# An extra first pass of PE's loop that branches over every lot, in a mixture-of-experts convolution

## The chip, the cores and the metric

One core of one Trainium2 chip runs the kernel, in float32. The metric is the time of one execution on the device, in microseconds. An engine is called PE (TensorE; PEld for its weight loads), DVE (VectorE), ACT (ScalarE), POOL (GpSimd) and SP (SyncE, which here issues DMAs only). PE is a pair: an instruction stream that holds waits, branches and register operations, and the array that executes weight loads and matmuls.

## The reference

The input x has 32 images of 32 channels and 32x32 pixels. Each channel of an image is normalised, the image is padded to 40x40, and cut into 5x5 patches of 10x10 pixels that overlap by two. Each patch is given to one of eight experts, a 3x3 convolution with bias and ReLU, chosen by a small linear gate; the result, times the gate's probability, is put back in place and added to x.

```python
patched = patchify(x, PS)                      # (32*25, 32, 10, 10)
feat = patched.mean(axis=(2, 3))
logits = feat @ Wg + bg
probs = jax.nn.softmax(logits, axis=-1)
routing = jax.nn.one_hot(jnp.argmax(logits, axis=-1), E, dtype=probs.dtype) * probs
...
combined = jnp.einsum('ne,encij->ncij', routing, outs)   # outs: relu(conv3x3 + bias) of each expert
...
x = x + _L0_conv_ref(_gn(x), ...)
```

## The kernel before

The images go in 8 groups of 4 (`GROUPS`, `GI`). A group has 100 patches, 25 for an image (`NP`), which run in 5 lots of 5 (`LOT`, `LOTS`). PE runs only the chosen expert for a patch: its weights are copied into `WS` beforehand, by an index that comes from the gate.

What each group goes through:
- DVE computes the statistics; ACT normalises the group into `XN` (L435), and ACT or DVE cuts it into windows `WIND`, which ACT writes to DRAM (`windows`, L478; for group 0 in two parts, L454 and L457).
- DVE computes the gate sums (`gate`, ending in `GATE`, L304); PE makes the logits of them (L524, `logits`); DVE chooses the expert (`routing`, from L309) and the probability (L322); PE's `picks` (L530, L532) turn these into indices; DVE's `selection` stores them (L331), and ACT (L465) and POOL (L231) copy the weights of each lot into `WS` by these indices.
- SP reads the windows back into `XG` with channels on the partitions (`read_upper`, L179; for the first two lots of group 0 `read_first`, L138), and two shifts of `XG` into itself (`shift`, L148) make the rows of the other two kernel taps. Lots are loaded in three parts: lots 0 and 1, lots 2 and 3, lot 4 (`PART`).
- PE's `conv` (L542) runs 12 matmuls for a patch position, 60 for a lot; in float32 each shows as two pairs of weight load and matmul in the trace. DVE transposes, weighs and adds, and SP stores.

What sets the order is written by hand. On SP, while turn g+1 of PE's loop runs: `read_upper(g+1, 0)` (waits for the first two lots of the turn before, L175), loads and a store, `shift(g+1, 0)`, `read_upper(g+1, 1)` and `(g+1, 2)` (each waits for the lots whose place it overwrites), then `shift(g+1, 1)` and `(g+1, 2)`. On DVE, ahead of its loop: routing and probability of group 0, the copy of group 1's windows (L382), selection 0, gate 1, statistics 2, routing and probability 1.

On PE, ahead of its loop stand the first `logits` (group 0), the first `picks`, the second `logits` (group 1) and the waits for the first data. Then one loop in hardware (`Fori`, L555) runs eight turns of one body: five lots, `picks` of the next group after lot 1, and `logits` of the group after that after lot 4. Each lot first waits for its weights (`act_copied`, `pool_copied`), a free bank and, for lots 0, 2 and 4, its data (`lower_loaded`). The loop's body is 305 matmul instructions long, 610 pairs in the trace.

Of the kernel before, what the change touches and what calls it, by code (L numbers as in the profile page):

```python
# [10 lines left out]
GI, GROUPS = 4, B // 4  # L11
# [8 lines left out]
LOT, LOTS = NB, NP // NB  # L20
# [18 lines left out]
PART = (0, 2, 4, LOTS)  # L39
SPLITS = len(PART) - 1  # L40
UPPERS = 16 * GI
LOWERS = 16 * (TAPS - 1)
FIRSTS = 16 * TAPS * GI - LOWERS
# [10 lines left out]
def build(nc, x, wgs, wtab, ones, consts, out):  # L54
# [3 lines left out]
    with ExitStack() as ctx:  # L58
# [6 lines left out]
        def sem(name):  # L65
            return ctx.enter_context(nc.semaphore(name))
# [33 lines left out]
        table_loaded, small_loaded, ones_loaded = sem("table_loaded"), sem("small_loaded"), sem("ones_loaded")  # L100
# [7 lines left out]
        first_gates_ready, gate_ready = sem("first_gates_ready"), sem("gate_ready")  # L108
        below_max, exp_done = sem("below_max"), sem("exp_done")
        first_pick_ready, pick_ready = sem("first_pick_ready"), sem("pick_ready")  # L110
        pick_done, index_ready = sem("pick_done"), sem("index_ready")
        own_ready, spread_ready = sem("own_ready"), sem("spread_ready")
        act_copied = [sem(f"act_copied{lot}") for lot in range(LOTS)]
        pool_copied = [sem(f"pool_copied{lot}") for lot in range(LOTS)]
        first_loaded = sem("first_loaded")
        upper_loaded = [sem(f"upper_loaded{part}") for part in range(SPLITS)]
        lower_loaded = [sem(f"lower_loaded{part}") for part in range(SPLITS)]
        conv_done = sem("conv_done")
        bank_free = [sem(f"bank_free{lot}") for lot in range(LOTS)]
# [400 lines left out]
        @block.tensor  # L520
        def _(pe):
            def logits():
                for i in range(SEG):
                    last = nc.tensor.matmul(logit_bank[0:GN, 0:E], CONST[:, C_HOME + GN * i:C_HOME + GN * (i + 1)],  # L524
                                            GATE[:, E * i:E * (i + 1)], start=i == 0, stop=i == SEG - 1)
                last.then_inc(logits_done, 1)

            def picks():
                for i in range(SEG):
                    nc.tensor.matmul(pick_bank[:, i:i + 1], CONST[0:GN, C_OWN + 128 * i:C_OWN + 128 * (i + 1)],  # L530
                                     PROB[0:GN], start=True, stop=True)
                nc.tensor.matmul(pick_bank[0:1, 8:8 + INDICES], LPICK[0:GN], CONST[0:GN, C_PAIR:C_PAIR + INDICES],  # L532
                                 start=True, stop=True).then_inc(pick_done, 1)

            def conv(n):
                lot = n // LOT
                for kx in range(TAPS):
                    for b in range(GI):
                        o = conv_bank[lot][b * C:(b + 1) * C, n % LOT * PIX:(n % LOT + 1) * PIX]
                        taps = bass.AP(XG, (b * NP + n) * PATCH + kx, [[KEPT, KP], [WIN, PS], [1, PS]])  # L540
                        column = (b % 2) * NW + kx * C
                        last = nc.tensor.matmul(o, WS[:, lot, n % LOT * 2 + b // 2, column:column + C], taps,  # L542
                                                start=kx == 0, stop=kx == TAPS - 1)
                return last

            pe.wait_ge(small_loaded, 16 * 2)
            pe.wait_ge(first_gates_ready, 1)
            logits()
            pe.wait_ge(first_pick_ready, 1)
            picks()  # L550
            pe.wait_ge(first_gates_ready, 2)
            logits()
            pe.wait_ge(ones_loaded, 16)
            pe.wait_ge(first_loaded, FIRSTS)
            with nc.tensor.Fori(1, GROUPS + 1) as turn:  # L555
                for lot in range(LOTS):
                    if lot in PART:
                        pe.wait_ge(lower_loaded[PART.index(lot)], turn * LOWERS)
                    pe.wait_ge(act_copied[lot], turn)
                    pe.wait_ge(pool_copied[lot], turn)  # L560
                    pe.wait_ge(bank_free[lot], turn)
                    for n in range(lot * LOT, (lot + 1) * LOT):
                        last = conv(n)
                    last.then_inc(conv_done, 1)
                    if lot == 1:
                        pe.wait_ge(pick_ready, turn)
                        pe.wait_ge(own_ready, turn)
                        picks()
                    if lot == LOTS - 1:
                        pe.wait_ge(gate_ready, turn)  # L570
                        logits()


def constants(bg):
# [59 lines left out]
```

## Time and profile before

| | before |
|---|---|
| median of 3 runs | 187.47 us (186.75 to 198.9) |
| span of the profiled execution | 183.0 us |
| PE busy | 101.4 us (55%) |
| PEld busy | 96.8 us (53%) |
| DVE busy | 120.7 us (66%) |
| ACT busy | 89.5 us (49%) |
| POOL busy | 76.3 us (42%) |
| chain that ended last | DMA 44%, PE 29%, SP's issues 14%, issue 5%, DVE 4%, ACT 2% |

For the profiled execution the page states its span, from the first to the last instruction; the time of a run holds what lies around it too. No engine is busy for the whole span. The chain that ended last says at each step what released the next; "issue" is time in which an engine waited for nothing that the profile shows. Queues named "instruction" carry the engines' code. The word "page" below is the profile's page.

### The profile page before, as it was taken

The page shows a single profiled execution, that of the slowest core. Times are in us where ns is not written, and L with a number is a line of the kernel's source. Part 1 is how long each engine was busy: PE and PEld are TensorE (multiplying, and loading weights), DVE is VectorE, ACT ScalarE, POOL GpSimd, SP SyncE. Part 2 cuts the span into 40 slices and gives each one's busy share as a digit, 9 for nine tenths or more (in the row PEclk, how much of TensorE's full clock was granted, in tenths as well). Part 3 has the DMA queues.
Part 4 walks back from the last instruction along what each step waited for, and adds up shares of the span by engine and source line. Part 5 has one row for each costly group of instructions (what it writes and reads, how often), then busy time and mean ns, then how long its engine had stood idle before and what let it go on. Part 6 is the DMA issues. An engine that isn't in the chain of part 4 may idle for free.

```text
span 183.0 us, 11466 instructions
## 1 busy us (share of the span) xinstructions
PE 101.4 (55%) x4894; PEld 96.8 (53%) x4894; DVE 120.7 (66%) x271; ACT 89.5 (49%) x253; POOL 76.3 (42%) x236
## 2 busy tenths in 40 slices
PE   0002166483599308970699119950996089849930
PEld 0002166473598308960698019940985089749930
DVE  4897972292189575985499187856699139591274
ACT  2585046762793448352864459145834451750000
POOL 0860257653602537065604481164504392776000
PEclk9999999879579855996579855995699859965995
DMA  6993999979479996999799997999899779798503
GB/s 208 355 393 150 223 365 306 319 231 359 102 265 377 309 333 178 416 261 386 191 402 297 278 321 270 382 220 393 243 381 326 251 182 329 255 268 274 220 0 115
DMA packets 40689, 50.93 MB, mean 278 GB/s; under 512 B 31040, under 2 KB 33216, under 8 KB 39744
## 3 DMA queue, kind: packets, MB, share of 16 engines
q1 hardware_dynamic: 37360, 39.89, 68.5%
q10 hardware_dynamic: 3312, 10.86, 16.6%
q8 instruction: 5, 0.08, 0.2%
q14 instruction: 12, 0.10, 0.2%
HBM read 17.32 MB, written 14.43 MB: 174 GB/s over the span
## 4 chain that ended last, share of the span: by engine, by line
DMA 44%; PE 29%; SPq 14%; issue 5%; DVE 4%; ACT 2%; DVEq 0%; ACTq 0%
PE conv_bank L542 29%; DMA XG<-windows 20%; DMA XG<-XG 19%; SPq L179 9%; DMA windows<-WIND 3%; SPq L148 2%; SPq L138 2%; DMA XT<-x 2%; DVE BLK L346 1%; ACT WIND L455 1%; DVE STATS L274 1%; ACT XN L435 1%; DVE BLK L350 1%; DVE XT L356 1%; ACT WIND L452 1%
## 5 line engine op out<-in xcount | busy, mean ns | idle before, releaser
L542 PE MATMUL conv_bank<-XG,WS 128*32 128x64 f32 x4800 | 89.1, 246 | 47.8 <-DMA XG<-XG 40.7
L542 PEld LDWEIGHTS conv_bank<-XG,WS 128*32 128x32 f32 x4800 | 85.9, 128 | 49.9 <-DMA XG<-XG 42.2
L231 POOL COPY WS<-WP 128x192 f32 x200 | 62.3, 359 | 85.6 <-issue 59.2
L465 ACT COPY WS<-WP 128x192 f32 x200 | 54.4, 348 | 67.8 <-issue 49.9
L339 DVE STREAM_TRANSPOSE YT<-conv_bank 128x320 f32<-128x320 f32 x40 | 19.3, 498 | 10.1 <-PE conv_bank L542 10.1
L524 PE MATMUL logit_bank<-GATE,CONST 128*100 128x8 f32 x40 | 6.1, 262 | 23.4 <-DVE GATE L304 23.4
L346 DVE STREAM_TRANSPOSE BLK<-YT 128x1024 f32<-128x1024 f32 x8 | 18.2, 2276 | 1.1
L274 DVE BATCH_NORM_STATS2 STATS<-XT 128x6 f32<-128x512 f32 x16 | 10.2, 680 | 13.1 <-DMA XT<-x 13.1
L524 PEld LDWEIGHTS logit_bank<-GATE,CONST 128*100 128x100 f32 x40 | 5.2, 199 | 24.8 <-issue 14.4
L446 ACT COPY WIND<-XN 128x2500 f32<-128x2500 f32 x6 | 14.4, 2398 | 0.2
L290 DVE TENSOR_REDUCE ROWSUM<-XN 128x136 f32<-128x1360 f32 x8 | 12.3, 1534 | 2.4 <-ACT XN L435 2.4
L356 DVE TENSOR_TENSOR XT<-BLK,XT 128x256 f32<-128x256 f32 x32 | 11.8, 423 | 0.1
L435 ACT ACTIVATE XN<-XT,NEGMR,RSTD 128x1024 f32<-128x1024 f32 x8 | 10.2, 1270 | 1.4 <-DVE NEGMR L286 1.4
L350 DVE SCALAR_TENSOR_TENSOR BLK<-BLK,PBM 128x1024 f32<-128x1024 f32 x8 | 9.9, 1236 | 0.3
L322 DVE RECIPROCAL PROB<-LSUM 100x1 f32<-100x1 f32 x8 | 1.3, 164 | 12.3 <-ACT LEXP L440 12.3
L251 POOL COPY WP<-BLK 128x768 f32<-128x768 f32 x8 | 6.9, 905 | 4.8 <-DMA BLK<-wtab 4.8
L530 PE MATMUL pick_bank<-PROB,CONST 100*128 100x1 f32 x36 | 5.9, 266 | 2.8 <-DVE PROB L322 2.8
L530 PEld LDWEIGHTS pick_bank<-PROB,CONST 100*128 100x128 f32 x36 | 5.1, 204 | 3.7 <-DVE PROB L322 2.9
L309 DVE SCALAR_TENSOR_TENSOR LOGIT<-logit_bank,CONST 100x8 f32<-100x8 f32 x8 | 1.1, 137 | 6.8 <-PE logit_bank L524 6.8
L295 DVE TENSOR_REDUCE SUMS<-ROWSUM 128x25 f32<-128x250 f32 x8 | 5.0, 627 | 0.3
L281 DVE TENSOR_SCALAR NEWT<-ROOT,VAR 128x1 f32<-128x1 f32 x8 | 2.2, 272 | 4.4 <-ACT ROOT L427 4.4
L302 DVE TENSOR_TENSOR PROD<-WGS,SUMS 128x400 f32<-128x400 f32 x8 | 4.6, 575 | 0.3
(39 smaller groups left out, 54.5 us busy)
## 6 DMA issues: line engine op xcount, KB each, us to landing
XG<-XG SPq DMA_DIRECT2D x30, 490.0 KB, 3.6
windows<-WIND ACTq DMA_DIRECT2D x7, 1250.0 KB, 6.5
XG<-windows SPq DMA_DIRECT2D x60, 125.0 KB, 3.9
XT<-x SPq DMA_DIRECT2D x8, 512.0 KB, 5.7
XG<-XG SPq DMA_DIRECT2D x16, 240.0 KB
out<-XT SPq DMA_DIRECT2D x7, 512.0 KB, 5.6
XG<-windows SPq DMA_DIRECT2D x32, 62.5 KB
XG<-ones SPq DMA_DIRECT2D x1, 1250.0 KB, 9.1
```

Of the source, the lines that this page charges most:

```text
L179: sp.dma_start(rows, source[:, first:last]).then_inc(upper_loaded[part], 16)
L231: last = nc.gpsimd.tensor_copy(WS[:, at % RING, ACT_PAIRS + i, :], WP[:, bass.ds(index[i], PAIR)])
L274: last = nc.vector.bn_stats(STATS[:, 6 * h:6 * h + 6], XT[g % XB][:, HALF * h:HALF * (h + 1)])
L290: nc.vector.tensor_reduce(bass.AP(ROWSUM, 0, [[NB * PITCH, 128], [NB, H + 2], [1, KEEP]]), bass.AP(XN, 0, [[PITCH * PITCH, 128], [PITCH, H ...
L339: nc.vector.transpose(to, conv_bank[at % NCB][:, 0:LOT * PIX].rearrange("p (n s q) -> p n s q", s=2, q=SQ)).then_inc(bank_free[lot], 1)
L346: then_next(nc.vector.transpose(BLK[:].rearrange("p (v h s q) -> p v h s q", v=KEEP, h=KEEP, s=2), blocks))
L350: then_next(nc.vector.scalar_tensor_tensor(patches, patches, 0.0, prob, ALU.max, ALU.mult))
L356: last = nc.vector.tensor_tensor(rows, strip, rows, ALU.add)
L435: nc.scalar.activation(inside, XT[g % XB][:].rearrange("p (h w) -> p h w", w=W), ACT.Identity, bias=NEGMR[:], scale=RSTD[:]).then_inc(norm ...
L446: nc.scalar.copy(*patches_of_image()).then_inc(windows_ready, 1)
L465: last = nc.scalar.copy(WS[:, at % RING, i, :], WP[:, bass.ds(index[i], PAIR)])
L542: last = nc.tensor.matmul(o, WS[:, lot, n % LOT * 2 + b // 2, column:column + C], taps, start=kx == 0, stop=kx == TAPS - 1)
```

## The change

PE's loop gets one more turn in front, number 0. The body of each lot stands under `If(turn >= 1)`, and what stood ahead of the loop stands at the body's end under `If(turn < 1)`. In turn 0 PE branches over each of the five lots and then executes the first logits, the first picks, the second logits and the waits for the first data; in turns 1 to 8 it executes the lots and branches over the rest. The matmuls, their order and their waits are the same. The other engines' programs are the same.

```diff
-            pe.wait_ge(small_loaded, 16 * 2)
-            pe.wait_ge(first_gates_ready, 1)
-            logits()
-            pe.wait_ge(first_pick_ready, 1)
-            picks()
-            pe.wait_ge(first_gates_ready, 2)
-            logits()
-            pe.wait_ge(ones_loaded, 16)
-            pe.wait_ge(first_loaded, FIRSTS)
-            with nc.tensor.Fori(1, GROUPS + 1) as turn:
+            with nc.tensor.Fori(0, GROUPS + 1) as turn:
                 for lot in range(LOTS):
-                    if lot in PART:
-                        pe.wait_ge(lower_loaded[PART.index(lot)], turn * LOWERS)
...
+                    with nc.tensor.If(turn >= 1):
+                        if lot in PART:
+                            pe.wait_ge(lower_loaded[PART.index(lot)], turn * LOWERS)
...
+                        if lot == LOTS - 1:
+                            pe.wait_ge(gate_ready, turn)
+                            logits()
+                with nc.tensor.If(turn < 1):
+                    pe.wait_ge(small_loaded, 16 * 2)
+                    pe.wait_ge(first_gates_ready, 1)
+                    logits()
+                    pe.wait_ge(first_pick_ready, 1)
+                    picks()
+                    pe.wait_ge(first_gates_ready, 2)
+                    logits()
+                    pe.wait_ge(ones_loaded, 16)
+                    pe.wait_ge(first_loaded, FIRSTS)
```

On PE, from the program's start to the end of lot 1, before (line, instruction, what it writes and reads, its shape, and how many of it):

```order
L520 UNCONDITIONAL_BRANCH
L524 MATMUL logit_bank<-GATE,CONST 100x8 x2
L530 MATMUL pick_bank<-PROB,CONST 128x1 x2
L532 MATMUL pick_bank<-CONST,LPICK 1x57
L524 MATMUL logit_bank<-GATE,CONST 100x8 x2
L555 UNCONDITIONAL_BRANCH
L555 ISA
L542 MATMUL conv_bank<-XG,WS 32x64 x120
L530 MATMUL pick_bank<-PROB,CONST 128x1 x2
L532 MATMUL pick_bank<-CONST,LPICK 1x57
```

The same stretch of PE with the change (L548 is the branch around a lot, L550 the product that its data's wait needs):

```order
L520 UNCONDITIONAL_BRANCH
L546 UNCONDITIONAL_BRANCH
L548 COMPARE_AND_BRANCH
L550 REGISTER_ALU
L542 MATMUL conv_bank<-XG,WS 32x64 x60
L548 UNCONDITIONAL_BRANCH
L548 COMPARE_AND_BRANCH
L542 MATMUL conv_bank<-XG,WS 32x64 x60
L530 MATMUL pick_bank<-PROB,CONST 128x1 x2
L532 MATMUL pick_bank<-CONST,LPICK 1x57
L548 UNCONDITIONAL_BRANCH
```

The first logits and picks have left this place, and each lot has a branch ahead of it and one behind it. The product for the wait, one for the whole turn before (the ISA row), now stands in each lot that needs it.

On PE, from the last lot to the end of the loop, before:

```order
L542 MATMUL conv_bank<-XG,WS 32x64 x180
L524 MATMUL logit_bank<-GATE,CONST 100x8 x2
L555 REGISTER_ALU
L555 COMPARE_AND_BRANCH
L58 UNCONDITIONAL_BRANCH
```

The same place with the change (L564 is the branch around the first logits and picks, L546 the loop's own count and branch back):

```order
L542 MATMUL conv_bank<-XG,WS 32x64 x60
L524 MATMUL logit_bank<-GATE,CONST 100x8 x2
L548 UNCONDITIONAL_BRANCH
L564 COMPARE_AND_BRANCH
L524 MATMUL logit_bank<-GATE,CONST 100x8 x2
L530 MATMUL pick_bank<-PROB,CONST 128x1 x2
L532 MATMUL pick_bank<-CONST,LPICK 1x57
L524 MATMUL logit_bank<-GATE,CONST 100x8 x2
L564 UNCONDITIONAL_BRANCH
L546 REGISTER_ALU
L546 COMPARE_AND_BRANCH
L58 UNCONDITIONAL_BRANCH
```

The first logits, picks and second logits have moved to the end of the body, so in the code they stand behind all five lots.

## Rows read from the trace of the kernel before

**Rows 1.** Chain that ended last, in time: start us, us, what

```profile
35.34 4.84 PE conv_bank L542 x214
40.18 0.77 issue
40.95 1.99 PE conv_bank L542 x127
42.94 4.69 issue
47.63 0.85 PE conv_bank L542 x19
...
54.47 0.60 SPq L179
...
63.61 5.86 DMA XG<-XG
```

**Rows 2.** PE's waits: for what, us in total, times, longest us

```profile
PE conv_bank L542 <- issue: 6.9, 3, 4.7
```

**Rows 3.** PE's timeline: start us, us, instructions, [idle before <- releaser]

```profile
14.27 0.81 PE L524 MATMUL logit_bank<-GATE,CONST 128*100 128x8 f32 x4 [14.27 <-DVE GATE L304]
...
25.28 4.70 PE L542 MATMUL conv_bank<-XG,WS 128*32 128x64 f32 x206
31.46 0.75 PE L542 MATMUL conv_bank<-XG,WS 128*32 128x64 f32 x34 [1.48 <-issue]
...
49.18 5.16 PE L542 MATMUL conv_bank<-XG,WS 128*32 128x64 f32 x240
...
55.41 5.25 PE L542 MATMUL conv_bank<-XG,WS 128*32 128x64 f32 x360 [0.34 <-DMA XG<-XG]
...
128.46 4.79 PE L542 MATMUL conv_bank<-XG,WS 128*32 128x64 f32 x240 [6.59 <-DMA XG<-XG]
...
162.71 6.35 PE L542 MATMUL conv_bank<-XG,WS 128*32 128x64 f32 x240 [3.49 <-DMA XG<-XG]
```

**Rows 4.** Instruction queues (packets, MB, share): whole span; 28.9 to 30.2; 66 to 183

```profile
q8 instruction: 5, 0.08, 0.2%
...
q8 instruction: 1, 0.02, 4.7%
...
q14 instruction: 8, 0.07, 0.2%
```

**Rows 5.** Stretches: us, busy time of each engine (instructions), PEclk, DMA share, GB/s

```profile
13.40:18.00 4.60, 0.91 (x5) 0.85 (x5) 3.57 (x15) 2.99 (x7) 0.00 (x0) 1.00 0.41 170
26.00:31.40 5.40, 3.98 (x190) 3.82 (x180) 1.72 (x9) 3.41 (x15) 2.70 (x10) 1.00 0.99 330
...
41.00:47.60 6.60, 1.94 (x127) 1.78 (x127) 1.37 (x5) 2.62 (x10) 2.88 (x10) 0.86 0.94 308
```

**Rows 6.** ACT's timeline: the write of group 2's windows to DRAM

```profile
38.46 0.33 ACTq L478 DMA_DIRECT2D windows<-WIND  x1
```

**Rows 7.** PE's branches at the loop's end: duration ns min/median/max, first and last start

```profile
L555 PEldq COMPARE_BRANCH  x8: 76/210/229, 47.8 to 174.8; - x8
```

**Rows 8.** DVE's timeline: where the first logits are read

```profile
16.69 0.16 DVE L309 SCALAR_TENSOR_TENSOR LOGIT<-logit_bank,CONST 100x8 f32<-100x8 f32 x1
```

**Rows 9.** SP's issues; landing of L148's in 38 to 52, and 41.5 to 46's reads

```profile
31.25 1.93 SPq L148 DMA_DIRECT2D XG<-XG  x2
...
39.89 1.39 SPq L148 DMA_DIRECT2D XG<-XG  x1
...
41.66 3.93 SPq L179 DMA_DIRECT2D XG<-windows  x4
...
48.56 2.52 SPq L179 DMA_DIRECT2D XG<-windows  x4
...
DMA to landing us min/median/max: 3.0/4.9/7.8
...
XG<-windows SPq DMA_DIRECT2D x4, 125.0 KB, 4.3
```

More of the change, by code:

```diff
@@ L544, in conv @@
                 return last
-            pe.wait_ge(small_loaded, 16 * 2)
-            pe.wait_ge(first_gates_ready, 1)
-            logits()
-            pe.wait_ge(first_pick_ready, 1)
-            picks()
-            pe.wait_ge(first_gates_ready, 2)
-            logits()
-            pe.wait_ge(ones_loaded, 16)
-            pe.wait_ge(first_loaded, FIRSTS)
-            with nc.tensor.Fori(1, GROUPS + 1) as turn:
-                for lot in range(LOTS):
-                    if lot in PART:
-                        pe.wait_ge(lower_loaded[PART.index(lot)], turn * LOWERS)
[L559 to L571, printed above, removed]
@@ new lines, in _ @@
+            with nc.tensor.Fori(0, GROUPS + 1) as turn:
+                for lot in range(LOTS):
+                    with nc.tensor.If(turn >= 1):
+                        if lot in PART:
+                            pe.wait_ge(lower_loaded[PART.index(lot)], turn * LOWERS)
+                        pe.wait_ge(act_copied[lot], turn)
+                        pe.wait_ge(pool_copied[lot], turn)
+                        pe.wait_ge(bank_free[lot], turn)
+                        for n in range(lot * LOT, (lot + 1) * LOT):
+                            last = conv(n)
+                        last.then_inc(conv_done, 1)
+                        if lot == 1:
+                            pe.wait_ge(pick_ready, turn)
+                            pe.wait_ge(own_ready, turn)
+                            picks()
[7 more added lines that the diff above has]
+                    pe.wait_ge(first_pick_ready, 1)
+                    picks()
+                    pe.wait_ge(first_gates_ready, 2)
+                    logits()
+                    pe.wait_ge(ones_loaded, 16)
+                    pe.wait_ge(first_loaded, FIRSTS)
```

## The prediction

> **What bounds the kernel now.** I read the chain that ended last first. Its merged pieces [rows 1] show what repeats once a turn: when PE has done lots 0 and 1, SP issues four reads of the next group's windows (54.47 in turn 2), these land, one shift XG<-XG is issued and lands at 69.47 (63.61 + 5.86), and PE's lot 0 of the next turn starts. In turn 8, too, PE's wait ahead of lot 0 (3.49 us) ends with that shift [rows 3]. In turn 1 the chain is another one: it runs through PE itself and holds two pieces in which PE waits for nothing the profile shows, 0.77 us at 40.18 and 4.69 us at 42.94 [rows 1]. With a third, 1.48 us ahead of 31.46 inside lot 1 [rows 3], they are the 6.9 us in 3 waits of [rows 2].
>
> What these are is read from PE's timeline and the DMA queues together. From the first stall to the second PE runs 34 convs, the picks (6 passes) and 214 convs, 254 pairs of weight load and matmul; from the second to the third it runs 127 [rows 1, 3]. They come at multiples of 127 pairs plus a few waits: the instruction stream has come to the edge of a block. Queue q8 carries 5 packets and 0.08 MB, so 16 KB each; one lies between 28.9 and 30.2 us, just ahead of the first resume, three more just ahead of what PE does next in turn 1, the fifth after turn 2, where nothing waits for it; from 66 us on only q14 carries instructions [rows 4]. So PE's code arrives in blocks of some 128 pairs. Two are there at the start, later ones come as PE gets near them, and once loaded they stay, since later turns run the same loop without such a stall [rows 2].
>
> By the Trainium skill ("Runtime: NRT & Kernel Launch", Instruction fetch mechanics) code is prefetched in order in 16 KiB blocks, and a taken branch to a block outside a window of two has to wait for a DMA. The trace agrees on the blocks; on a window of two it does not, as the loop's 610 pairs are nearly five blocks and turns 2 to 8 show no wait for a refetch [rows 2, 4].
>
> **What the change does to the code.** Its first pass executes no lot. It jumps five times over 60 to 63 matmul instructions, each two pairs in the trace, so over 120 to 126 pairs, about one block a jump. It steps into every block of the loop, and four of them are not there yet. They are fetched while PE is idle (until 14.27 [rows 3]), and turn 1 should find them all. The price is that the first logits stand behind four fetches.
>
> **Price of the first pass.** How long from PE's step into one block until the next can be run: for the first stall the step lies 127 pairs ahead of its 206th conv, at conv 79, 25.28 + 79 x 4.70/206 = 27.1, and PE goes on at 31.46: 4.4 us. For the second, conv 87 of the 214, 35.34 + 87 x 4.84/214 = 37.3, to 40.95: 3.6 us. For the third, 40.95 to 47.63: 6.7 us [rows 1, 3]. No row shows a fetch by a branch or so early. From below it can't be under the transfer itself (4.7% of 16 engines over 1.3 us: 0.98 us [rows 4]); from above I take 6.7. The stretch around the first had a DMA share of 0.99, the third's 0.94, while 13.4 to 18 us has 0.41 [rows 5]. I choose 4.0, the middle of the two that had no 1250 KB windows write beside them; the third ran inside that write (issued at 38.46 [rows 6]). A taken compare-and-branch is 0.21 us [rows 7], mostly inside the fetches. PE is free at about 1 us, so the first logits start at D = 1 + 4 x 4.0 + 0.2 = **17.2 us** instead of 14.27; the ends are 5 and 28.
>
> By the Trainium skill ("Advanced Engine Details and Errata", Control Flow Timing) a compare-and-branch costs about 108 ns, which would take at most 0.5 us off D for five; the row has 210 ns for its median and 76 ns for the shortest, and the row decides.
>
> What D may cost: the logits take 0.81 us, and VectorE first reads them at 16.69 [rows 3, 8], so 1.6 us of delay is free. At D = 17.2 VectorE's routing of group 0 starts at 18.05, 1.4 us late, and behind it in order the copy of group 1's windows, the index (for which the copies on ACT and POOL wait) and the second gate, for which PE's second logits wait. So lot 0 starts at 26.7 instead of 25.28. Lots 0 and 1 took until 32.2 (31.46 + 0.75) with 1.48 us of stall in them; without it they end at 32.1. SP is busy with shifts until 31.25 + 1.93 = 33.2 [rows 9] and reaches its wait for lot 1 only then. So nothing is lost up to D = 18.3; from there each microsecond delays SP's next reads and with them turn 2, one for one. Lot 2 waits for its own shift until 35.34 in either case.
>
> **What the removed stalls give.** Turn 1's convs ended at 48.48 (47.63 + 0.85); without 0.77 and 4.69 they end at 43.0. That is not 5.5 us won, since other things end soon after:
> - Turn 2's lot 0 needs the shift whose second half is issued at 39.89. Its landing takes up to 7.8 us [rows 9], so 47.7. PE started that lot at 49.18 [rows 3]: 1.5 us is all it can gain.
> - SP's third read of group 1 waits for turn 1's last lot. It was issued at 48.56; now SP is through with the read before it at 41.66 + 3.93 = 45.6 and goes on, 2.9 us earlier [rows 9]. Its shifts then wait for landings (median 4.3 us), the first at about 49.5, the second at 51: SP is free at about 52.
> - The reads at 54.47, which start the loop of [rows 1], need SP and the end of lot 1. Lots 0 and 1 take 4.79 us in one turn and 6.35 in another [rows 3], so from 47.7 they end at 52.5 to 54.1.
>
> So these reads move from 54.47 to between 52.6 and 54.1, 0.4 to 1.9 us earlier. I take the middle, **-1.1 us**. After them every turn repeats the same chain, which carries the gain to the end.
>
> **What the branches add in turns 1 to 8.** A compare that falls through ahead of each lot, and at two more of them a register operation. The unconditional branch at each lot's end goes to the next instruction; I take none for it (a rival, below). The row nearest for the compare is its shortest, 76 ns [rows 7]. PE's array lags behind its instruction stream: the 360 convs of lots 2 to 4 run in 5.25 us without a break, although the waits of two lots lie among them [rows 3]. Below, 0; above, 0.11 us uncovered at lot 1 of seven turns (0.8) and at lots 3 and 4 of the last (0.2). At lot 0 they hide under the shift's wait. I take **+0.3 us**.
>
> **Sum.** -1.1 + 0.3 = -0.8 us, a span of 182.2 against 183.0. The page gives no more of that execution than its span; the median of the runs is 187.47, 4.5 us above it, so the forecast is 187.47 - 0.8 = **186.7 us**.
>
> **Rivals.**
> - The first pass is slower than the idle time can hide (the other side). If each block takes 6.7 us, as the third did, D = 28 and turn 2 comes 9.7 us later than in my case: -0.8 + 9.7 = +8.9, 196.4 us. It decides at D = 22.9, 5.4 us a block: there the sum is +3.75, 2%. For it: the mean of the three prices is 4.9. Against it: the share of 0.41 towards the end, and two prices of three below 4.5. Chance that D goes past 20: 0.22, past 22.9: 0.14.
> - Turn 2's shift lands sooner, since turn 1 is drawn together differently: 4.9 us after its issue is the median [rows 9]. Then lot 0 starts at 44.8 and SP's 52 is the bound: -2.5 + 0.3, 185.3 us. Against it: the windows write that crowds it is still there. Chance 0.12, of which 0.05 reaches more than 2%.
> - The change doesn't do what it says: the blocks of the first pass are not kept. Then the stalls stay, lots 0 and 1 end 1.4 us later, 0.4 of it past SP's 33.2, and the branches cost 0.3: 188.2 us. By the skill's window of two (named above) this is what would come out. Against it: the loop kept its blocks in turns 2 to 8. Chance 0.05.
> - The branch at each lot's end costs a taken one's 0.21 us: with the compare 0.3 at lot 1 in seven turns and 0.6 in the last turn, 2.7 instead of 0.3: 189.1 us. Against it: the loop of before begins with one, and no row holds it. Chance 0.05.
>
> The forecast itself has 0.56; its own range is 185.5 to 188.5.
>
> **How the numbers follow.** A measurement here tells about 2%, 3.75 us, from no change. Faster by that: 0.05 from the second rival and 0.02 of the forecast's own tail. Slower: 0.14 from the first, 0.06 from the tails of the last two and of the forecast. Within: 0.73. The range runs from 184.8, below the second rival, to 192.5, a D of 24: it leaves out about 0.07 below and 0.12 above.
>
> **What would show it.** In the changed profile q8 moves four packets before the first logits, and PE's timeline has no wait of its own in turn 1. The first logits' start is D. Lot 0 of turn 2 waits for DMA XG<-XG and starts at about 47.7; the reads before turn 3 start at 52.6 to 54.1. It would be wrong if D is above 20 and VectorE's LOGIT waits for PE by more than 3 us, if PE still stalls in turn 1, or if lots 2 to 4 take visibly more than 5.25 us in later turns.

## The result, and the profile after

The change made the kernel slower: a median of 191.0 us (189.59 to 191.85) against 187.11 us, a ratio of 1.0235 with a 95% interval of 1.0164 to 1.0306. On a second chip the same kernel came out at 1.0373 (1.0308 to 1.0438). That it is slower is clear; that it is slower by more than 2% is not, as the first interval begins below that. The forecast was no change, 186.7 us; the measured time lies inside the stated range of 184.8 to 192.5, in the part kept for a D of up to 24. A ratio compares the fast runs alone, those within 1.5% of the fastest of their kernel; over the medians of all runs it comes out smaller where the kernel before had many slower runs beside it, 1.024 on the second chip and 1.007 for e12_warm_18 below. The profiled execution took 191.85 us, its span is 190.1 us.

The page's lines on the instruction queue and on PE's largest group, after:

```profile
q8 instruction: 5, 0.08, 0.2%
L542 PE MATMUL conv_bank<-XG,WS 128*32 128x64 f32 x4800 | 89.3, 245 | 40.2 <-DMA XG<-XG 36.7
L524 PE MATMUL logit_bank<-GATE,CONST 128*100 128x8 f32 x40 | 5.8, 253 | 38.7 <-issue 22.0
```

PE's busy time is what it was. Its convs wait no more for an end of the code, but the first logits now wait 22.0 us for "issue". PE's timeline, after, answers to [rows 3] (start us, us, instructions, idle before and its releaser):

```profile
22.02 0.81 PE L524 MATMUL logit_bank<-GATE,CONST 128*100 128x8 f32 x4 [22.02 <-issue]
...
30.48 0.83 PE L524 MATMUL logit_bank<-GATE,CONST 128*100 128x8 f32 x4 [5.11 <-DVE GATE L304]
34.63 4.99 PE L542 MATMUL conv_bank<-XG,WS 128*32 128x64 f32 x240 [3.32 <-DMA XG<-windows]
...
40.18 5.50 PE L542 MATMUL conv_bank<-XG,WS 128*32 128x64 f32 x357
46.76 0.52 PE L524 MATMUL logit_bank<-GATE,CONST 128*100 128x8 f32 x4 [1.08 <-DVE GATE L304]
```

Turn 1 runs without a stall: its lots 2 to 4 take 5.5 us instead of 13.1. But lot 0 starts at 34.63 instead of 25.28 and waits for a DMA. What the 22 us are, the branches around the lots tell (line, engine, duration ns min/median/max, first and last start; each row one or two branches of pass 0):

```profile
L548 PEldq COMPARE_BRANCH  x2: 4673/5716/6759, 1.4 to 6.1; - x2
L548 PEldq COMPARE_BRANCH  x1: 4779/4779/4779, 13.0 to 13.0; - x1
L548 PEldq COMPARE_BRANCH  x1: 3859/3859/3859, 17.9 to 17.9; - x1
...
q8 instruction: 4, 0.07, 1.0%
```

Four of the five jumps take 4.67, 6.76, 4.78 and 3.86 us, 20.07 us together (the first jump of the pass, into a block that was there, took 0.36), and up to 21.9 us q8 has moved four of its five packets (last row). These four are jumps into a block that is not there. The Trainium skill ("Runtime: NRT & Kernel Launch", Instruction fetch mechanics) says that such a branch waits for a DMA, and on that the trace agrees with these four rows.

The chain that ended last shows how the lateness travels (start us, us, what; ACT's copies, its loads of indices into registers, and pieces called "issue" are left out):

```profile
15.39 6.63 issue
22.02 0.82 PE logit_bank L524 x4
...
23.26 0.24 DVE LMINUS L312
...
23.59 0.24 ACTq L138
...
45.55 0.33 ACTq L478
...
59.91 0.21 ACT LEXP L440 x2
60.15 0.07 DVE PROB L322
...
64.83 1.35 DVE XT L356 x4
66.20 0.35 SPq L183
66.60 1.14 SPq L148
67.78 5.46 DMA XG<-XG
...
73.28 6.15 PE conv_bank L542 x239
```

In [rows 1] the chain of this stretch runs through PE, SP and the transfers. Here it goes from the first logits into ACT's queue, and the profile follows it there from 23.6 to 59.9: first the six reads of the first windows (L138), which stand behind the first exponential, then copies, the write of the next windows (L478) and more copies, until the exponential of group 2 comes at 59.91. ACT is not busy all that time: "issue" pieces of 2.85 us at 30.13 and 3.34 us at 47.95 are waits for which the profile names no cause. On VectorE the sum of group 0 (L356) hangs on that, SP's store of it (L183) on the sum, and the shift that turn 3 needs stands behind the store in SP's queue.

### The profile page after: what moved, and what is told of

It reads as the page before. It is cut to its first block, busy times and chain, and to the rows that moved or that the text cites. A ratio compares the mean times of both kernels' runs of the same rounds, so it can differ in the third digit from the quotient of the medians.

```text
span 190.1 us, 11548 instructions
## 1 busy us (share of the span) xinstructions
PE 101.3 (53%) x4894; PEld 96.2 (51%) x4894; DVE 121.5 (64%) x271; ACT 89.5 (47%) x253; POOL 75.4 (40%) x236
## 4 chain that ended last, share of the span: by engine, by line
DMA 31%; PE 16%; SPq 15%; issue 12%; DVE 11%; ACTq 7%; ACT 6%; DVEq 0%
DMA XG<-windows 17%; PE conv_bank L542 16%; DMA XG<-XG 12%; SPq L179 11%; SPq L148 4%; ACTq L127 4%; ACT WS L465 4%; DVE BLK L346 2%; DMA XT<-x 2%; ACTq L138 2%; DVE STATS L274 1%; DVE BLK L350 1%; DVE XT L356 1%; ACT WIND L446 1%; DVE WP L369 1%
## 5 line engine op out<-in xcount | busy, mean ns | idle before, releaser
L231 POOL COPY WS<-WP 128x192 f32 x200 | 61.6, 356 | 92.6 <-issue 75.6
L356 DVE TENSOR_TENSOR XT<-BLK,XT 128x256 f32<-128x256 f32 x32 | 11.8, 423 | 0.1
L304 DVE TENSOR_REDUCE GATE<-PROD 128x16 f32<-128x400 f32 x8 | 4.6, 570 | 0.3
```

The lines of the kernel that those rows point to most:

```text
L231: last = nc.gpsimd.tensor_copy(WS[:, at % RING, ACT_PAIRS + i, :], WP[:, bass.ds(index[i], PAIR)])
L356: last = nc.vector.tensor_tensor(rows, strip, rows, ALU.add)
```

## The experiments

Fifteen kernels ran, one of them the changed kernel again. They are grouped by question. A ratio is against the kernel before, measured beside it on the same chip.

### Is it the late logits, or the branches?

**e2_late_logits** is the kernel before, with the first logits held by POOL:

```diff
             last.then_inc(pairs_laid, 1)
+            for i in range(11):
+                last = nc.gpsimd.tensor_copy(bass.AP(WS, i * E * NW, [[RING * PAIRS * PAIR, KP], [NW, E], [1, NW]]),
+                                             lay_even(i % E)[1])
+            last.then_inc(held, 1)
             pool.wait_ge(pairs_laid, 3)
...
             pe.wait_ge(first_gates_ready, 1)
+            pe.wait_ge(held, 1)
             logits()
```

> The kernel before, unchanged in PE's code, but the first logits also wait for POOL, which after its eight copies of the table (12.0 us) does eleven more of 0.9 us into a place that is written again later: the first logits start at about 22 us, as in the changed kernel (22.02). Theory A (the late first logits are the loss): turn 2's lot 0 starts at 53 to 55 us against 53.35 in the changed kernel, and the time is that of the changed kernel, 191, or up to 3 us more, since the three stalls of turn 1 are still there. Theory B (the loss is in the branches of turns 1 to 8): about 187, as before.

Measured: 1.0352 (1.0236 to 1.0469), first logits at 21.62 us. The loss of the changed kernel is there without its code. Turn 2 starts at 58.84, later than the 53 to 55 expected, in a profiled execution of 197.31 us, the longest of the five.

**e3_branches** is the kernel before with the lots under a branch and no pass 0:

```diff
             with nc.tensor.Fori(1, GROUPS + 1) as turn:
                 for lot in range(LOTS):
-                    if lot in PART:
...
+                    with nc.tensor.If(turn >= 1):
+                        if lot in PART:
...
```

> The kernel before with each lot under a branch that is never taken (turns 1 to 8, no first pass, first logits ahead of the loop). Theory A: at most +0.8 us against before; the gap ahead of lot 4 grows from 0.04 to about 0.24 us, and the stalls of turn 1 stay (three waits, 6 to 8 us together). Theory B: the whole difference of the changed kernel is here, +4 us.

Measured: 0.9971 (0.9870 to 1.0073). Theory B falls: the branches cost nothing that can be measured, though up to 0.7% (1.4 us) is not excluded.

### Does a first pass that costs no time gain anything?

**e4_spread** puts the pieces of pass 0 between the jumps:

```diff
                     with nc.tensor.If(turn >= 1):
...
+                    if lot == 2:
+                        with nc.tensor.If(turn < 1):
+                            pe.wait_ge(small_loaded, 16 * 2)
+                            pe.wait_ge(first_gates_ready, 1)
+                            logits()
+                    if lot == 3:
+                        with nc.tensor.If(turn < 1):
+                            pe.wait_ge(first_pick_ready, 1)
+                            picks()
                 with nc.tensor.If(turn < 1):
-                    pe.wait_ge(small_loaded, 16 * 2)
-                    pe.wait_ge(first_gates_ready, 1)
-                    logits()
-                    pe.wait_ge(first_pick_ready, 1)
-                    picks()
                     pe.wait_ge(first_gates_ready, 2)
                     logits()
```

> The changed kernel with the three pieces under the branch of pass 0 put where their block comes in: first logits behind lot 2's place, first picks behind lot 3's, second logits behind lot 4's. Theory A: PE has two fetches behind it at 12 to 13 us, the first logits start at about 14.3 as in the kernel before, the other two fetches run while PE waits for VectorE, turn 1 has no stall, turn 2's lot 0 starts at about 47.7 and the time is 0 to 2 us under before, 185.5 to 187.5. If a block is fetched only when PE jumps to it, the picks come 3 us and the second logits 4 us late, and the time is 187 to 189. Theory B: about 191.

Measured: 1.0003 (0.9922 to 1.0083). PE's timeline of e4_spread, turn 1 and the start of turn 2:

```profile
15.71 0.80 PE L524 MATMUL logit_bank<-GATE,CONST 128*100 128x8 f32 x4 [15.71 <-DVE GATE L304]
...
27.70 4.91 PE L542 MATMUL conv_bank<-XG,WS 128*32 128x64 f32 x240 [1.99 <-DMA XG<-windows]
...
37.15 5.18 PE L542 MATMUL conv_bank<-XG,WS 128*32 128x64 f32 x240 [3.81 <-DMA XG<-XG]
42.64 1.88 PE L542 MATMUL conv_bank<-XG,WS 128*32 128x64 f32 x120 [0.30 <-issue]
...
48.15 2.15 PE L542 MATMUL conv_bank<-XG,WS 128*32 128x64 f32 x72 [3.18 <-DMA XG<-XG]
```

The stalls are gone, and what remains of "issue" is 0.30 us at lot 4 (branch, product, two waits). The first logits come 1.4 us after the 14.3 expected, as the gate is later (see the last section). Turn 2 starts at 48.15, 1.0 us before [rows 3], waiting for its shift as predicted. The time does not move. It is a net, since lot 0 of turn 1 starts 2.4 us later than in [rows 3].

**e8_hidden** goes further: PE waits for `small_loaded` ahead of the loop, and the pieces stand one lot earlier.

```diff
+            pe.wait_ge(small_loaded, 16 * 2)
             with nc.tensor.Fori(0, GROUPS + 1) as turn:
...
+                    if lot == 1:
+                        with nc.tensor.If(turn < 1):
+                            pe.wait_ge(first_gates_ready, 1)
+                            logits()
+                    if lot == 2:
+                        with nc.tensor.If(turn < 1):
+                            pe.wait_ge(first_pick_ready, 1)
+                            picks()
+                    if lot == 3:
+                        with nc.tensor.If(turn < 1):
+                            pe.wait_ge(first_gates_ready, 2)
+                            logits()
```

> The first pass with all four fetches beside waits: PE first waits for the small constants (about 9 us), then jumps over lots 0 and 1, and the first logits stand behind lot 1's place, the first picks behind lot 2's, the second logits behind lot 3's. While PE waits for VectorE the next block comes in. The first logits start at 14.3 to 15.5, turn 1 has no stall. If the stalls were worth what the prediction gave them, turn 2's lot 0 starts at about 47.7 and the time is 0.5 to 1.5 us under before (ratio 0.992 to 0.997). If SP's chain hides them wholly, the ratio is 1.00. If a first pass costs by itself (branches, fetches beside the first loads), it is 1.01 or more.

Measured: 1.0003 (0.9944 to 1.0062), first logits at 14.68. Loading the code beside PE's waits gains nothing here, to within 0.6%. This too is a net: the first logits are 0.4 us and lot 0 of turn 1 (27.98) 2.7 us later than in [rows 3], so what the removed stalls are worth by themselves is not separated.

### How much does lateness cost, with the code loaded?

**e10_warm_late** and **e12_warm_18** are e8_hidden with the hold of e2_late_logits, of eleven and of seven copies; **e9_logits_at_18** is the kernel before with the hold of seven. The edit is that of e2_late_logits with `range(7)`.

> e8 with the first logits held by POOL until about 22 us: the code is loaded, turn 1 has no stall, and only the lateness of the changed kernel is left. If the lateness of the first logits is the whole loss, the ratio is that of the changed kernel in this call, 1.02 to 1.035. If the loss is in the fetches or branches of the first pass, it is that of e8.

> The kernel before with the first logits held by POOL until about 18.2 us (seven more copies). The prediction says that nothing is lost up to 18.3: ratio 1.00. If each microsecond past VectorE's 1.6 us of slack counts, because everything behind the routing on VectorE and ACT is late, the loss is 2 to 2.5 us: 1.010 to 1.014.

> e8 (code loaded by a first pass beside waits) with the first logits held by POOL until about 18.5 us instead of 22. Theory 1 (lateness alone counts, whatever the code does): as e9, where the code was not loaded ahead, 1.02 to 1.035. Theory 2 (there is slack up to 18.3 us, as predicted, and in e9 it was used up by the stalls of turn 1, which had grown to 12 us): 1.00 to 1.01. The steady loss for each microsecond of lateness beyond VectorE's slack would make it 1.013.

**r_after** is the changed kernel again, without an edit, beside e8, e9 and e10.

> The changed kernel again, beside the others on one chip: first logits at about 22 us, ratio 1.02 to 1.035. If it is 1.03, the three moves on ACT (e1, e6, e7: 1.033, 1.033, 1.035) changed nothing; if it is 1.02, they made it slower.

| kernel | first logits at, us | stalls in turn 1 | ratio (95%) |
|---|---|---|---|
| e3_branches | 14.17 | yes | 0.997 (0.987 to 1.007) |
| e8_hidden | 14.68 | no | 1.000 (0.994 to 1.006) |
| e4_spread | 15.71 | no | 1.000 (0.992 to 1.008) |
| e5_light_start (next section) | 18.02 | no | 1.013 (0.998 to 1.028) |
| e12_warm_18 | 18.54 | no | 1.020 (1.012 to 1.028) |
| e9_logits_at_18 | 18.69 | yes | 1.029 (1.019 to 1.040) |
| e2_late_logits | 21.62 | yes | 1.035 (1.024 to 1.047) |
| e10_warm_late | 21.66 | no | 1.047 (1.038 to 1.056) |
| r_after | 21.78 | no | 1.037 (1.031 to 1.044) |
| the changed kernel, first chip | 22.02 | no | 1.024 (1.016 to 1.031) |

Kernels whose first logits start by 15.7 us lose nothing; those that start them from 18 us on come out 1.3 to 4.7% slower (the lowest, e5_light_start, with an interval that holds 0), whatever makes them late, and whether turn 1 stalls or not. The order among the late ones is not settled, as their intervals overlap or stand beside different chips. e12_warm_18 loses 2.0% (1.2 to 2.8%), 3.7 us of 187.2, for 4.3 us of lateness against [rows 3]; a slack up to 18.3 would have left 0.2 us of that. Between 15.71 and 18.02 nothing was run, so where the loss begins is open.

Two expectations were too low: e9 gave 1.029 instead of 1.010 to 1.014, e10 1.047 instead of 1.02 to 1.035. That e9 loses more than e12 fits the stalls, which its turn 1 still has (10.6 us, not the 12 of e12's expectation), but the intervals overlap. So do those of e10 and the changed kernel on the same chip. The hold by POOL does slow VectorE beside it: the product ahead of the gate takes 1.23 us in e12 instead of 0.58 in e8, and the gate's sums start at 14.72 instead of 13.49. But after that VectorE waits 1.67 us for the first logits, and ACT 2.59 us, so this does not reach what stands behind them.

### What makes a fetch long?

**e5_light_start** takes transfers away from the start of the changed kernel:

```diff
-            sp.dma_start(bass.AP(XG, TAPS * KEPT, [[ROWS * KEPT, C], [1, KEPT]]), ones).then_inc(ones_loaded, 16)
-            load_x(2)
             read_first(sp, FIRST_SP)
+            sp.dma_start(bass.AP(XG, TAPS * KEPT, [[ROWS * KEPT, C], [1, KEPT]]), ones).then_inc(ones_loaded, 16)
+            load_x(2)
```

> The changed kernel, but SP issues the load of ones (1250 KB) and of the third x group (512 KB) only after its first reads of windows, so that far less is moved between 5 and 13.5 us. If the transfers in flight make the four fetches slow (4.7, 6.8, 4.8 and 3.9 us in the changed kernel), the second and third shrink to 4 us or less and the first logits start at 17 to 19 us. If a fetch has its length by itself, they start at 22 again. The time hangs on the later loads too: ones now land at about 24 to 28 us, so lot 0 can be late by that, and the time says little.

The stretches of the jumps (us, busy time of PE, PEld, DVE, ACT, POOL, PEclk, DMA share, GB/s), first of the changed kernel, second and third jump:

```profile
6.10:12.90 6.80, 0.00 (x0) 0.00 (x0) 6.14 (x12) 5.63 (x7) 6.29 (x8) 1.00 0.99 397
12.90:17.70 4.80, 0.00 (x0) 0.00 (x0) 4.07 (x10) 3.30 (x6) 0.56 (x1) 1.00 0.53 214
```

and of e5_light_start, second, third and fourth jump, with their branches (second and third, then third and fourth):

```profile
6.20:9.60 3.40, 0.00 (x0) 0.00 (x0) 2.80 (x6) 3.04 (x5) 2.88 (x4) 1.00 0.48 181
9.60:13.00 3.40, 0.00 (x0) 0.00 (x0) 3.33 (x7) 2.57 (x3) 3.40 (x5) 1.00 0.46 175
13.00:17.70 4.70, 0.00 (x0) 0.00 (x0) 4.09 (x10) 3.32 (x6) 0.58 (x1) 1.00 0.43 159
...
L548 PEldq COMPARE_BRANCH  x2: 3239/3309/3379, 6.2 to 9.7; - x2
L548 PEldq COMPARE_BRANCH  x2: 3239/3959/4679, 9.7 to 13.0; - x2
```

With the DMA engines half as busy (0.48 instead of 0.99) the second jump takes 3.38 us instead of 6.76. The third takes 3.24 instead of 4.78, at 0.46 instead of 0.53, and the first logits start at 18.02. So these two fetches got shorter when less was moved beside them. But the mean share of a stretch does not set its length: the fourth jump of e5_light_start has the lowest share, 0.43, and takes 4.68 us, against 3.86 in the changed kernel at 0.55. What in the traffic holds a fetch up is not shown. The ratio, 1.0131 (0.9980 to 1.0282), fits the table above, but ones and x land later here too.

### Which queue carries the lateness on?

Three kernels move ACT's work in the changed kernel: **e1_act_reads_first** the six reads, **e6_write_first** the write of group 1's windows, **e7_both_first** both; the edit shown is that of e7_both_first.

```diff
-            exponent(0)
             read_first(act, FIRST_ACT)
+            exponent(0)
+            write_windows(1)
             act.wait_ge(pairs_laid, 3)
             act.wait_ge(index_ready, 1)
             copies(0, 0)
-            write_windows(1)
```

> The changed kernel, but ACT issues its six reads of the first windows ahead of the first exponential instead of behind it. In the changed kernel the exponential waits for the first logits until 23.53 us, the reads are issued from 23.59 and lot 0 of turn 1 waits for them until 34.63. Theory A1 (turn 2 hangs on the end of turn 1's lot 1): lot 0 starts at about 31.6, lot 1 ends 3 us earlier, turn 2's lot 0 starts at about 50.5 and the time is 188. Theory A2 (turn 2 hangs on ACT's write of group 1's windows, issued at 29.16 behind the first copies and landed at 40.23): lot 0 starts at 31.6 too, but turn 2's lot 0 stays at 52 to 53.5 and the time at 190 to 191.

> The changed kernel, but ACT issues the write of group 1's windows ahead of its first copies: at about 27 us, when VectorE has cut them, instead of 29.16. Theory A1: lot 0 stays at 34.6, turn 2 and the time stay (190 to 191). Theory A2: the write lands 2 us earlier, at about 38, SP's reads start at lot 1's end, 39.5, and turn 2's lot 0 is 0.5 to 2 us earlier: 189.5.

> Both moves on ACT in the changed kernel. If both lot 1's end and the write of group 1's windows hold turn 2 back, only this kernel gains: lot 0 at about 31.6, the write landed at about 37, SP's reads from there, turn 2's lot 0 at about 50 and the time at about 188, half of the loss back. If the write alone holds it, it gives what e6 gives; if lot 1's end alone, what e1 gives.

Measured: 1.0332 (1.0247 to 1.0417), 1.0327 (1.0242 to 1.0412) and 1.0349 (1.0256 to 1.0441). Both theories miss. Turn 2 does come back, to 48.02, 50.22 and 48.80 us, as early as before or nearly, and the loss stays: r_after, the changed kernel without these moves, has 1.037. In e7_both_first, PE's timeline from turn 2 on and SP's wait in that stretch:

```profile
48.80 5.80 PE L542 MATMUL conv_bank<-XG,WS 128*32 128x64 f32 x240 [2.03 <-ACT WS L465]
59.67 0.77 PE L530 MATMUL pick_bank<-PROB,CONST 100*128 100x1 f32 x4 [5.07 <-DVE PROB L322]
...
72.23 5.83 PE L542 MATMUL conv_bank<-XG,WS 128*32 128x64 f32 x240 [2.34 <-DMA XG<-XG]
...
SPq L183 <- DVE XT L356: 6.5, 1, 6.5
```

Turn 2 starts early only to wait for ACT: for its copies, then 5.07 us for the probability of group 2, which ACT's exponential feeds; and SP sits 6.5 us at the store, ahead of turn 3's shift. Turn 3 starts at 72.23, against 73.28 in the changed kernel.

So the store was taken out of the shift's way, in e7 (**e13_e7_store_behind**), in the changed kernel (**e14_store_behind**) and, as a control, in the kernel before (**e15_before_store_behind**):

```diff
-                if g > 0:
-                    store(g - 1)
                 if g + 1 < GROUPS:
                     shift(sp, g + 1, 0)
+                if g > 0:
+                    store(g - 1)
+                if g + 1 < GROUPS:
```

> e7 with SP's store of the group before put behind the first shift of the next group instead of ahead of it. In e7 SP sits 6.5 us in front of the first store, which waits for VectorE's sum; VectorE waits for the exponential of group 2 behind ACT's late copies; the shift behind the store is issued at 65.76 and turn 3 starts at 72.23. Theory S (the store carries the lateness of ACT into the loop of SP and PE): the shift is issued when its reads have landed, at about 62.5, turn 3's lot 0 starts at about 68.5, and 2 to 4 us come back: ratio 1.01 to 1.02 instead of 1.035. Theory L (the whole pipeline is late by then, whatever SP does): turn 3 waits for ACT's copies instead, ratio 1.03 to 1.035.

> The changed kernel with the same move of the store. There the reads ahead of the shift land at 65.16 and the shift goes at 66.60, so the store costs 1.4 us at most in turn 3. Theory S: turn 3's lot 0 about 1 us earlier, ratio 0.005 to 0.01 lower than the changed kernel's 1.024 to 1.037. Theory L: unchanged.

> The kernel before with the same move, as a control. SP does not wait at the first store there (the shift behind it waits 2.9 us for its reads), so both theories expect no change: ratio 0.99 to 1.005.

Measured: 1.0358 (1.0246 to 1.0471), 1.0321 (1.0173 to 1.0468) and, the control, 1.0352 (1.0237 to 1.0466). The control misses: ahead of the shift the store fills SP's wait for the reads, behind it the store holds up what SP issues next. In the control's trace SP's next reads are issued 2.20 us after the shift that turn 3 needs (66.34 after 64.14), in the kernel before 1.37 us (64.32 after 62.95), and much the same a turn later; that this is the control's whole loss is not shown. So these ratios do not tell how much the store costs the late kernel. The trace of e13_e7_store_behind tells what it was run for (SP's shift, then PE's timeline):

```profile
61.59 1.26 SPq L148 DMA_DIRECT2D XG<-XG  x2
...
60.96 1.01 PE L531 MATMUL pick_bank<-PROB,CONST 100*128 100x1 f32 x4 [5.30 <-DVE PROB L323]
...
62.02 8.15 PE L543 MATMUL conv_bank<-XG,WS 128*32 128x64 f32 x357
...
71.85 3.59 PE L543 MATMUL conv_bank<-XG,WS 128*32 128x64 f32 x240 [0.65 <-issue]
```

The shift goes at 61.59 instead of 65.76, and turn 3 still starts at 71.85: PE, which waited 5.3 us for the probability, is not done with turn 2 before. Theory S falls as the only way. In these kernels the lateness of ACT reaches turn 3 through PE's picks as well as through SP's store.

How the loss goes on from turn 3 is open. ACT's exponentials of groups 2 and 7, before, in the changed kernel and in e12_warm_18:

```profile
51.38 0.20 ACT L440 ACTIVATE LEXP<-LMINUS 100x8 f32<-100x8 f32 x1
148.82 0.20 ACT L440 ACTIVATE LEXP<-LMINUS 100x8 f32<-100x8 f32 x1
...
59.82 0.20 ACT L440 ACTIVATE LEXP<-LMINUS 100x8 f32<-100x8 f32 x1
155.83 0.20 ACT L440 ACTIVATE LEXP<-LMINUS 100x8 f32<-100x8 f32 x1
...
56.53 0.20 ACT L445 ACTIVATE LEXP<-LMINUS 100x8 f32<-100x8 f32 x1
152.83 0.20 ACT L445 ACTIVATE LEXP<-LMINUS 100x8 f32<-100x8 f32 x1
```

and PE's lot 0 of turn 3 before, of turns 3 and 8 in e12_warm_18, and of turn 8 in the changed kernel:

```profile
69.51 5.23 PE L542 MATMUL conv_bank<-XG,WS 128*32 128x64 f32 x240 [7.37 <-DMA XG<-XG]
...
69.78 6.06 PE L547 MATMUL conv_bank<-XG,WS 128*32 128x64 f32 x240 [2.44 <-DMA XG<-XG]
166.35 5.18 PE L547 MATMUL conv_bank<-XG,WS 128*32 128x64 f32 x240 [2.42 <-DMA XG<-XG]
...
169.56 5.18 PE L542 MATMUL conv_bank<-XG,WS 128*32 128x64 f32 x240 [3.04 <-DMA XG<-XG]
```

On ACT the lateness stays: 8.4 us at group 2 and 7.0 at group 7 in the changed kernel, 5.2 and 4.0 in e12. On PE, e12 starts turn 3 only 0.3 us late. From turn 3 to turn 8 it then takes 96.6 us and the changed kernel 96.3, against 93.2 before (162.71 [rows 3] less 69.51). Why these turns are longer no run tells. These are single executions, and executions of one kernel differ by 2 us and more.

## Why the prediction was wrong

- **What bounds the kernel, and what the stalls are:** held for the kernel before. The four jumps wait for four blocks of q8, turn 1 has no stall after them, and turns 2 to 8 do not wait for one.
- **The price of a block, 4.0 us:** mis-sized. The four jumps took 4.67, 6.76, 4.78 and 3.86, 5.0 on the mean, and D was 22.02 instead of 17.2. The trace of before gave 3.6 to 6.7; I took the middle of the two lower ones because a large write ran beside the third. That was misread: the write issued at 38.46 [rows 6] lies inside the second one's own 37.3 to 40.95, and group 1's write, issued at 23.11 and landed 6.6 us later, ends inside the first one's 27.1 to 31.46. So no price came from a stretch without such a write, and nothing favoured 4.0 over the mean of 4.9. The stretch of the second jump had a share of 0.99, and e5_light_start shows that this fetch, the longest, shrinks to 3.38 us when less is moved beside it. By my own sum D = 22.0 gives +2.9 us instead of -0.8: 3.7 of the 4.7 us between the forecast of -0.8 and the 3.9 by which the medians differ.
- **"Nothing is lost up to D = 18.3":** wrong, and the step that failed in kind and not only in size. I let VectorE's queue and PE's second logits carry the delay, and measured the slack at SP's wait for lot 1. I named the copies on ACT but did not go through the rest of ACT's queue: six reads of the first windows stand behind the first exponential, the write of group 1's windows behind the first copies, and from there on all of ACT's work for the next groups. In its place the runs showed a loss of 2.0% (1.2 to 2.8%) at 18.54 in e12_warm_18, where this step gives 0.2 us. ACT waited 6.0 us for the first logits in the changed kernel, with nothing else to do, and its exponentials stay late to the end. Why it does not catch up is open: its queue is not full, as from 14 to 62 us its copies wait 17.0 us for something that the profile does not name, against 19.8 us before.
- **The gain of 1.1 us from the removed stalls:** not seen. Turn 2 did start 1.0 us earlier in e4_spread, as worked out, but e4 and e8 give 1.000 with intervals of 0.6 to 0.8%, which hold 0; the predicted 0.6% lies inside e4's and at the edge of e8's, so it is not ruled out.
- **The branches, +0.3 us:** not contradicted by e3_branches, whose interval of 1% either way is too wide to test it.
- **The rivals:** the first one's mechanism, a first pass slower than the idle time hides, is what happened, at a smaller D than the 22.9 from which it was to decide. The blocks were kept, so the third rival did not come; the 2.7 us of the fourth, 1.4%, lie outside e3's interval. The second rival's start of turn 2 at 44.8 was not seen (48.15 in e4_spread).

## What to carry to other kernels

Work moved ahead of something must fit into the idle time in front of every consumer of it, and the consumer's whole queue counts, DMAs and all: follow the first result through each in-order engine until the chain of waits is reached again, not only to the next wait. An engine that waits for a late result with nothing else to do can stay late to the end, as ACT did here, even if moves elsewhere bring one of its consumers back in time. A stall that the chain of waits shows as 5 us can be worth much less, if what stands behind it is due at nearly the same time.

## What the runs showed of the hardware

A taken branch into code that is not loaded took 3.2 to 6.8 us in the changed kernel and e5_light_start, and one that falls through 0.07 us (the shortest of the group in the changed kernel is 64 ns). Six blocks of 16 KB stayed loaded on PE, the two that it started with and the four fetched, as q8 moved five packets in all. A load beside a fetch is late: with one in flight at 3.8 us the load of the weight table, issued at about 1.2 us, took 5.4 us to land instead of 4.0, and the first gate started 1.3 us later. It took 5.4 to 5.6 us in all nine kernels with a fetch at that time, 3.9 to 4.0 in the eight without (e8_hidden among them). The rows of the changed kernel and of e8_hidden:

```profile
BLK<-wtab SPq DMA_DIRECT2D x1, 384.0 KB, 5.4
...
BLK<-wtab SPq DMA_DIRECT2D x1, 384.0 KB, 3.9
```
